# Output transposes behind the third score pair of key tile 2, half bursts of key tile 1 behind its second and fourth pair

### What is the reference?

```python
def _mha(x, wq, wk, wv, wo, bias):                     # 16 heads of 8
    scores = jnp.einsum('bqhd,bkhd->bhqk', q, k) / np.sqrt(dh) + bias
    a = jax.nn.softmax(scores, axis=-1)
    o = jnp.einsum('bhqk,bkhd->bqhd', a, v).reshape(b, s, dm)
    return o @ wo
...
grid_bias = -dist                                       # dist = |i - j|
reg_bias = jnp.where(dist <= 1, 0.0, NEG)
ent_bias = jnp.where(idx[:, None] // 2 == idx[None, :] // 2, 0.0, NEG)
sem_bias = jnp.zeros((s, s), jnp.float32)
...
nx = _ln(x, ln1_g, ln1_b) * (1 + sc_m[:, None, :]) + sh_m[:, None, :]
o1 = _mha(nx, grid_wq, grid_wk, grid_wv, grid_wo, gb)
o2 = _mha(nx, reg_wq, reg_wk, reg_wv, reg_wo, rb)
o3 = _mha(nx, ent_wq, ent_wk, ent_wv, ent_wo, eb)
o4 = _mha(nx, sem_wq, sem_wk, sem_wv, sem_wo, sb)
gate = jax.nn.softmax(jnp.concatenate([o1, o2, o3, o4], axis=-1) @ fus_wg + fus_bg, axis=-1)
fused = (gate[..., 0:1] * o1 + gate[..., 1:2] * o2 + gate[..., 2:3] * o3 + gate[..., 3:4] * o4) @ fus_wo
x = x + g_m[:, None, :] * fused
...
```

### What was edited?

In every step the four pairs of a key tile now go in plain order, with a half burst behind the second and the fourth. In key tile 1 this moves the first half burst (key tile 0 of the same step) from behind the third pair to behind the second. The output transposes move from behind the first pair of key tile 2 to behind its third; in the last step they stay behind the first. Key tiles 0 and 3 keep their order.

```diff
--- before.py
+++ after.py
@@ -38,6 +38,7 @@
 O_AT = (10, 11)
 BULK = 112
 HEADS = (1, 0, 3, 2)
+BACK_AT = (2, 2)
 LOC_SOFT = 4
 WO_AT, FOLD_AT, MT_AT = 4, 6, 11
 TOKENS = 2 * NT + NT // 2
@@ -1293,17 +1294,12 @@
                 for kt in range(QT):
                     if kt == 0 and n + 2 < STEPS:
                         pe.wait_ge(load_done[(n + 2) % 4], LOADS * ((n + 2) // 4 + 1))
-                    score_pair(n, kt, 0)
-                    if kt == 2:
-                        o_back(n)
-                    score_pair(n, kt, 1)
-                    if kt == 1:
-                        score_pair(n, kt, 2)
-                    weighted_behind(n, kt, 0)
-                    if kt != 1:
-                        score_pair(n, kt, 2)
-                    score_pair(n, kt, 3)
-                    weighted_behind(n, kt, 1)
+                    for j in range(G):
+                        score_pair(n, kt, j)
+                        if j % 2 == 1:
+                            weighted_behind(n, kt, j // 2)
+                        if (kt, j) == (BACK_AT if n + 1 < STEPS else (2, 0)):
+                            o_back(n)
                     if kt == 0 and n + 1 < STEPS:
                         max_t(n + 1)
```

### What did one profiled run look like?

The page is one execution under the profiler, slowest core; times in us unless marked ns, Lnnn a source line. Parts: engine busy times, 40 slices in busy tenths (PEclk is TensorE's granted clock), DMA queues, the critical chain, the costliest instruction groups (busy, mean ns, idle before and its releaser), DMA issues.

```text
span 297.0 us, 7012 instructions
## 1 busy us (share of the span) xinstructions
PE 278.8 (94%) x2733; PEld 146.1 (49%) x2733; DVE 235.3 (79%) x527; ACT 195.3 (66%) x375; POOL 96.0 (32%) x148
## 2 busy tenths in 40 slices
PE   8789998979999999999998999999999799998984
PEld 4356754533443433433433433443535576757863
DVE  3767696879999999899899899899221869886693
ACT  2685344968888888888897888888886322123522
POOL 5133111019679121123633664436400010203130
PEclk9999999999999999999999999999999999999999
DMA  7996964912202202101101102200000000000002
GB/s 251 225 307 209 359 183 130 264 39 58 56 2 57 57 1 58 56 8 49 56 18 40 56 5 57 56 0 4 4 0 2 0 0 3 0 1 2 0 0 74
DMA packets 17949, 20.41 MB, mean 69 GB/s; under 512 B 1942, under 2 KB 16858, under 8 KB 17502
## 3 DMA queue, kind: packets, MB, share of 16 engines
q1 hardware_dynamic: 17916, 19.96, 22.6%
HBM read 10.84 MB, written 6.82 MB: 59 GB/s over the span
## 4 chain that ended last, share of the span: by engine, by line
PE 71%; DVE 9%; ACT 9%; SPq 4%; DMA 3%; issue 2%; POOL 0%; ACTq 0%; DVEq 0%
PE ps L1166 21%; PE ps L1119 15%; PE ps L1142 6%; PE ps L1070 5%; ACT parts L555 4%; PE ps L1179 3%; PE ps L1128 3%; SPq L269 3%; PE ps L1322 2%; PE ps L1151 2%; PE ps L1257 2%; PE ps L1077 2%; DMA stk<-mrow 2%; PE ps L1053 2%; PE ps L1333 2%
## 5 line engine op out<-in xcount | busy, mean ns | idle before, releaser
L734 DVE TENSOR_REDUCE mneg<-ps 128x1 f32<-128x512 f32 x256 | 159.8, 681 | 19.7 <-PE ps L1128 16.9
L555 ACT ACTIVATE parts<-ps 128x512 f32<-128x512 f32 x256 | 137.5, 592 | 27.7 <-PE ps L1151 15.0
L1142 PE MATMUL ps<-stk 63*128 63x512 bf16 x256 | 87.3, 384 | 1.2 <-ACT kv L535 0.7
L1119 PE MATMUL ps<-stk 60*128 60x512 bf16 x256 | 83.8, 383 | 3.5 <-DMA stk<-mrow 1.6
L1166 PE MATMUL ps<-parts,vb 128*32 128x256 f32 x1024 | 81.0, 391 | 0.2 <-ACT oev L546 0.2
L1119 PEld LDWEIGHTS ps<-stk 60*128 60x128 bf16 x256 | 21.1, 93 | 57.5 <-issue 27.2
L1151 PE MATMUL ps<-cb 64*128 64x128 bf16 x256 | 33.4, 215 | 0.0
L348 POOL CAST mprt<-mneg 128x16 bf16<-128x16 f32 x16 | 3.4, 212 | 92.6 <-DVE mneg L734 69.2
L1128 PE MATMUL ps<-cb 64*128 64x128 bf16 x256 | 32.1, 215 | 0.0
L1166 PEld LDWEIGHTS ps<-parts,vb 128*32 128x32 f32 x1024 | 20.6, 108 | 21.8 <-issue 9.9
L1142 PEld LDWEIGHTS ps<-stk 63*128 63x128 bf16 x256 | 22.4, 93 | 8.9 <-ACT parts L555 4.9
(11 more groups left out here) (162 smaller groups left out, 367.6 us busy)
## 6 DMA issues: line engine op xcount, KB each, us to landing
kv<-kv SPq DMA_DIRECT2D x2, 896.0 KB
stk<-qk_gk SPq DMA_DIRECT2D x16, 96.0 KB, 2.2
stk<-qk_gq SPq DMA_DIRECT2D x16, 96.0 KB, 2.3
stk<-qk_sk SPq DMA_DIRECT2D x16, 96.0 KB, 2.2
stk<-qk_sq SPq DMA_DIRECT2D x16, 96.0 KB, 2.3
stk<-mrow SPq DMA_DIRECT2D x64, 3.0 KB
wc<-pk_c SPq DMA_DIRECT2D x1, 1024.0 KB, 6.3
qk_gk<-parts SPq DMA_DIRECT2D x2, 384.0 KB, 3.7
```

The costliest lines, as they stand in the source:

```text
L555: act.activation(a_buf[:, (4 * n + kt) % A_BUFS, h, :], bank(st_bank(n, kt, pos)), ACT.Exp) \
L734: dve.tensor_reduce(mneg[:, step % 2, r:r + 1], bank(s_bank(step, r)), AX.X, ALU.max, negate=True) \
L1119: ins = pe.matmul(dst, stk[at:at + MROW, u, 1, pair, P * q:P * (q + 1)], stk[at:at + MROW, u, 0, pair, :], start=True, stop=u % 2 == 1)
L1142: ins = pe.matmul(bank(st_bank(step, kt, pos)), stk[at:at + MROW + PARTS, u, 0, pair, P * kt:P * (kt + 1)], stk[at:at + MROW + PARTS, u, 1 ...
```

### How fast was the old version?

| what | before |
|---|---|
| device time, median of 3 | 299.52 us (299.21 to 300.58) |
| the profiled execution's own time | 298.92 us |
| span of the profile | 297.0 us |
| PE busy | 278.8 us (94%) |
| DVE busy | 235.3 us (79%) |
| ACT busy | 195.3 us (66%) |
| POOL busy | 96.0 us (32%) |
| chain that ended last, PE / DVE / ACT | 71% / 9% / 9% |
| granted TensorE clock | 1.0 |

### What was expected?

The prediction took TensorE to set the pace in the 16 attention steps, with VectorE close behind. Each pair of steps keeps 0.1 us, 0.7 us over seven pairs: 299.5 - 0.7 = 298.8 us, range 297.2 to 300.6.

### Did it help?

The kernel needs nearly the same time, 0.4% less.

| what | before | after |
|---|---|---|
| device time, median | 299.44 us (298.82 to 301.20) | 298.44 us (297.35 to 299.93) |
| ratio | | 0.996, 95% interval 0.9941 to 0.998 |
| the profiled execution's own time | 298.92 us | 297.35 us |
| span of the profile | 297.0 us | 295.6 us |
| PE / DVE / ACT busy | 94% / 79% / 66% | 93% / 81% / 66% |

The new order is 1.0 us faster by the medians. The executions fall into two groups by granted clock, and among those at 0.997 or above the median is 297.7 us after (13 executions), against 299.2 us in 18 executions of the kernel before that were taken beside the experiments, so the gain there is about 1.5 us, near the 1.40 us of the span. Up to the steps, each line has a number higher by one in the kernel after (L1119 is L1120, L1166 is L1167, L734 is L735).

A forecast was written before the change was run, and what follows sets the result against it.

The forecast's parts named there:

- PE (TensorE) sets the pace and its work is unchanged: Attention steps: a pair takes 21.8 us and holds 20.77 to 21.71 us of PE time; only waits can move.
- VectorE starves in key tile 2 and enters the next step about 0.3 us earlier: Steps with bias products: waits of 0.33 and 0.32 us ahead of two reductions go, so VectorE enters the next step earlier.
- What the lead is worth: Per pair of steps: 0.1 us kept, from exps released a little earlier; over seven pairs 0.7 us.
- The half burst of key tile 1: Steps without bias: burst waits for the output bank's eviction, starts about 178.24 instead of 178.56; third pair loses the gain.
- The way to the other side: Half burst meets the output bank's eviction in every step; missing by 0.2 us in all 15 gives 302.5 us; slower 0.14.

### Why was the prediction right, and which step of it missed?

**The time.** The prediction said 298.8 us and a gain of 0.7 us, 0.1 us from each of seven pairs of steps. The kernel went from 299.44 to 298.44 us. The size for each pair was nearly right: of the seven stretches from an odd step (scores without bias) to an even one, six gave 0.12 to 0.14 us each and the one in which VectorE has a long reciprocal gave 0.18 us, 0.94 us in all in the profiled executions. That was luck: the 0.1 us was an estimate that no sum stood behind, and the gain came at another place and by another wait than the prediction named. The rest of the 1.40 us by which the profiled span fell was not forecast: 0.39 us between steps 14 and 15 and 0.28 us between steps 0 and 1, less 0.21 us lost ahead of the first eviction and behind the last.

**The main cause.** Moving the output transposes behind the third score pair of key tile 2 keeps VectorE fed there, so its row maxima are ahead by 0.4 us in key tile 3, measured from the step's eviction of the output bank, and the fourth score pair of key tile 3 in the odd steps no longer waits for its bank. Before, the reduction that frees this bank ended at 184.47 us and the pair started at 184.53, 0.34 us behind the third pair; after, that reduction ended 0.1 us before even the third pair started, and the transposed product of the fourth followed about 0.22 us behind the third's (two products, of 0.39 and 0.38 us, in one stretch of 0.60 us). With the transposes moved alone the stretch fell from 10.82 to 10.70 us, as with the full change; with key tile 1 reordered alone it stayed at 10.82; and with the row maxima halved, so that VectorE was idle much more, the old order had 10.70 us as well.

**PE (TensorE) sets the pace and its work is unchanged.** Right in the main: no instruction came or went, and in the middle steps what moved were waits of 0.1 to 0.4 us. The 94% of busy time did not show how much there was to win. The Trainium skill, page "Perfetto Trace Analysis", section "Identifying the Most-Contended Engine", says that the matmul busy share is not a good measure of how near TensorE is to its limit. The trace agrees: in a pair of steps PE was recorded busy for 21.75 of 21.84 us before, and after for 21.45 of 21.71 us, with 274 products recorded in both. The pair lost 0.13 us where only 0.09 us had been recorded as idle.

**VectorE starves in key tile 2 and enters the next step about 0.3 us earlier.** The first half is right: its waits ahead of the reductions fell from 8.3 to 2.2 us over steps 2 to 13. The second half was wrong. Measured from the odd step's eviction, VectorE starts the odd step only 0.14 us earlier, and at the first reduction of key tile 2 nothing of that is left (2.90 us before, 2.95 after). The lead that counts arises inside the odd step: its own two waits of 0.22 and 0.20 us in key tile 2 are gone, and the first reduction of key tile 3 starts at 5.79 instead of 6.20 us. The prediction named such waits only for the steps with bias products.

**What the lead is worth.** This step was wrong as to the place and the wait. The prediction had the 0.1 us come from exps released a little earlier. What came instead was that a score product no longer waits for a reduction, 0.12 us behind the eviction in key tile 3 of the odd steps. The six stretches that end at an odd step's eviction kept their 11.02 us.

**The half burst of key tile 1.** The prediction said that in the odd steps the burst would start 0.32 us earlier behind the eviction and that the third pair behind it would lose what was gained. The net is right, nothing gained in the plain stretches: with key tile 1 reordered alone they stayed at 10.82 us. The sizes were off, and the cause is stricter than the prediction had it. The burst came 0.75 us behind the eviction's start instead of 0.97, 0.22 us earlier, and the third score product came 1.32 us behind it instead of 0.65. Neither mattered: in the order before, in the new one, with either part alone and in both orders with halved maxima, the fourth pair's transposed product starts 1.57 to 1.59 us behind the eviction's start, because it waits for ScalarE's eviction, copy and first exp. The exception is step 9, with the long reciprocal. What TensorE does before then, in whichever order, is done in the shadow of that.

**What the prediction left out.** Between steps 14 and 15 the reorder of key tile 1 saved 0.39 us, 12.19 to 11.80 us. There the f32 transposes of the output tiles follow the second and the fourth pair. In the old order the third pair stood alone between two groups of f32 work and the fourth alone too, each taking 0.43 us up to the next f32 group (210.86 to 211.29 and 211.86 to 212.29). In the new order both run together in 0.47 us (210.34 to 210.81). The prediction counted the changes between score products and f32 work for the plain steps, where they stay four in key tile 1, and not for this step, where they fall from six to four. With key tile 1 reordered alone this stretch was 11.81 us, with the transposes moved alone 12.19.

**The way to the other side.** The fear was that the half burst would meet the eviction in every step. PE's waits for the eviction did rise from 0.2 us, once, to 3.0 us, 9 times. In the even steps from 2 to 14, which the prediction gave 0.1 us of slack, none appeared. In each odd step from 1 to 13 the 0.26 us lies ahead of the product that ScalarE holds up anyway. The stretches from an even to an odd step stayed at 11.02 us.

**What stays open.** The stretch from step 0 to step 1 fell by 0.28 us. There PE waits for the rows of maxima that a DMA brings, and that stretch scattered from 12.07 to 12.56 us over the six kernels, each profiled once, with no visible relation to the edit: 12.56 us was the new order with halved maxima. Its cause is not shown.

### What carries over to other kernels?

When the pace-setting engine looks full, look for the spot where the second engine has just no lead, and find the nearest place ahead of it where that engine starves. Here moving 0.66 us of other work by two score pairs filled that place, cost nothing that shows, and paid 0.12 us once in every second step. A lead won further upstream can be used up before it reaches the spot, as the 0.14 us here, so follow it reduction by reduction. Moving work that stands ahead of a wait on a third engine paid nothing here, and the sign of it was that a product kept a fixed distance to that engine's work in every order. Steps at the edges of a loop carry extra work, so count the groups of work there apart.

### What did the runs show of the hardware?

Two bf16 products on different halves of the array's rows need not start in program order. In the fourth pair the score product (L1120) stands ahead of the transposed product (L1143) in the program, and in the kernel after the second of the two L1143 in the stretch at 183.34 starts ahead of the L1120 at 183.69: both L1143 together are recorded for 0.60 us from 183.34 and the second takes 0.38 us, so it starts at about 183.57. Before the change the score product had to wait for a reduction that ended at 184.47, and both started together at 184.53. The exp that frees the transposed product's bank had ended by 184.17, so the wait of the product on one half seems to have held the other half back too; with the reductions out of the way the loss of 0.12 us was gone. 0.34 us between the transposed products of the third and fourth pair then, against 0.22 us now, is the 0.12 us. The Trainium skill, page "TensorE: Matmul & The Clock Gate", section "The mechanism", says that matmuls start and end strictly in program order; the starts recorded here differ from that for two products on different rows, and the measurement decides. The ends are modelled in this profile, so nothing is said of them.
